# Reading two score banks of the ring with one VectorE instruction

### What is the reference?

```python
q, k, v = (qkv[0], qkv[1], qkv[2])
attn = jnp.einsum('bhnd,bhmd->bhnm', fake_quant(q), fake_quant(k)) * scale
attn = jax.nn.softmax(attn, axis=-1)
out = jnp.einsum('bhnm,bhmd->bhnd', attn, fake_quant(v))
out = out.transpose(0, 2, 1, 3).reshape(B, N, C)
oq = fake_quant(out)
```

### What was edited?

`score_units_read_together` walks the fixed order of units and picks pairs of neighbouring units of scores, of the same image and the same half of its heads, that lie in banks next to each other without wrapping from the third to the first. For such a pair VectorE waits until both banks are filled, takes the maxima of both in one instruction, and frees both banks when it ends. The second unit's own reduction is left out. The rule picks 149 pairs among the 512 units of scores, four or five for each image: for image 4, for instance, heads (2, 3), (5, 6), (9, 10) and (14, 15), numbered by their slots. The three banks become one PSUM tensor. Two heads' columns in the tile of maxima are reached with a stride, and the banks are read in reverse order where the second head's column comes first.

```diff
+def score_units_read_together():
+
+    pairs, last = set(), -2
+    order = sorted(UNIT, key=UNIT.get)
+    for k, (u, v) in enumerate(zip(order, order[1:])):
+        if k > last + 1 and k % BANKS < BANKS - 1 and u[0] == v[0] == "scores" and u[1] == v[1] and u[2] // 8 == v[2] // 8:
+            pairs.add(u[1:])
+            last = k
+    return pairs
+
+
+PAIRS = score_units_read_together()
...
-            pS = [ps(f"pS{a}", [P, 2, N]) for a in range(BANKS)]
+            pS_all = ps("pS", [P, BANKS, 2, N])
+            pS = [pS_all[:, a, :, :] for a in range(BANKS)]
...
                 def reduce(n, c):
-                    h = J * (c // J) + head_of(c)
-                    filled(dve, "scores", n, c)
+
+                    if (n, c - 1) in PAIRS:
+                        return
+                    count = 2 if (n, c) in PAIRS else 1
+                    heads = [J * (e // J) + head_of(e) for e in range(c, c + count)]
+                    bank = UNIT["scores", n, c] % BANKS
+                    filled(dve, "scores", n, c + count - 1)
                     if n >= 2 and c % 8 == 0:
 
                         dve.wait_ge(s_m, 2 * (n - 2) + c // 8 + 1)
-                    nc.vector.tensor_reduce(nm[n % 2][:, :, h], bank_of("scores", n, c)[:, :, :], AXX, ALU.max, negate=True).then_inc(s_free, 1)
-
+                    if count == 1:
+                        o, i_ = nm[n % 2][:, :, heads[0]], pS[bank][:, :, :]
+                    else:
+                        o = nm[n % 2][:, :, min(heads):max(heads) + 1:max(heads) - min(heads)].rearrange("p q u -> p u q")
+                        i_ = pS_all[:, bank:bank + 2, :, :]
+                        if heads[0] > heads[1]:
+                            i_ = i_[:, ::-1, :, :]
+                    nc.vector.tensor_reduce(o, i_, AXX, ALU.max, negate=True).then_inc(s_free, count)
```

### What did one profiled run look like?

How to read it: one execution, slowest core, us unless ns; L and a number is a source line. 1 busy time by engine, 2 the same in 40 slices (tenths; PEclk the granted TensorE clock), 3 DMA queues, 4 the chain that set the end, 5 groups by cost and what they waited for, 6 DMA issues and landing times.

```text
span 853.0 us, 19520 instructions; the slowest of 8 cores (844.8 to 853.0 us)
## 1 busy us (share of the span) xinstructions
PE 812.3 (95%) x7399; PEld 526.3 (62%) x7406; DVE 671.5 (79%) x1476; ACT 528.8 (62%) x685; POOL 430.7 (50%) x592
## 2 busy tenths in 40 slices
PE   5899999998999999999999999999999899999996
PEld 5899999787884333333333333333333478888885
DVE  3777666497999999999999999999997645454434
ACT  3544444597881588888998888888888132332221
POOL 5338433164664745567787875655540413323333
PEclk9999999999999999999999999999999999999999
DMA  8765554069783444234432222212201001112221
GB/s 198 201 189 185 186 186 148 2 232 312 269 306 146 126 143 135 90 135 142 143 116 58 76 88 88 88 56 78 89 14 51 2 27 60 53 38 64 87 63 37
DMA packets 30892, 100.32 MB, mean 118 GB/s; under 512 B 4144, under 2 KB 6320, under 8 KB 30672
## 3 DMA queue, kind: packets, MB, share of 16 engines
q1 hardware_dynamic: 30800, 99.08, 36.0%
HBM read 67.54 MB, written 27.33 MB: 111 GB/s over the span
## 4 chain that ended last, share of the span: by engine, by line
DVE 48%; PE 40%; issue 6%; DMA 4%; ACT 1%; POOL 0%; POOLq 0%; SPq 0%; DVEq 0%; ACTq 0%
DVE neg_max L1177 32%; PE pc L486 16%; PE pA L1618 6%; PE pG L1596 6%; PE pU L1596 6%; DVE qT L1187 2%; DMA xin<-x 2%; DVE K L1220 2%; DVE pair_excess L683 2%; DVE K L1217 2%; DMA qkv_scratch<-vt 2%; DVE qkv_neg_min L671 1%; PE pq L570 1%; DVE vt L665 1%; DVE attn_own L681 1%
## 5 line engine op out<-in xcount | busy, mean ns | idle before, releaser
L1177 DVE TENSOR_REDUCE neg_max<-pS 128x2 f32<-128x512 f32 x512 | 320.3, 699 | 0.5 <-PE pS L980 0.5
L1119 ACT ACTIVATE probs<-pST,exp_scale 128x1024 f32<-128x1024 f32 x256 | 276.0, 1116 | 41.7 <-PE pST L1016 36.9
L1048 PE MATMUL pO<-probs,V 128*32 128x256 f32 x2048 | 163.0, 391 | 0.9 <-ACT ot L1126 0.9
L980 PE MATMUL pS<-K,Q 32*128 32x256 bf16 x518 | 100.3, 273 | 5.7 <-DVE neg_max L1177 1.9
L1422 POOL TENSOR_TENSOR prod_lo<-raw,prod_hi 128x512 fp32r<-128x512 f32 x36 | 46.8, 1301 | 110.8 <-ACT prod_hi L1491 110.8
L993 PE MATMUL pS<-K 128*128 128x256 bf16 x506 | 98.8, 277 | 3.8 <-DVE neg_max L1177 1.9
L1016 PE MATMUL pST<-qT,K 32*128 32x256 bf16 x1024 | 100.0, 272 | 0.0
L980 PEld LDWEIGHTS pS<-K,Q 32*128 32x128 bf16 x518 | 29.0, 92 | 90.9 <-DVE neg_max L1177 46.2
L309 POOL TENSOR_TENSOR gray_lo<-gray,gray_hi 128x516 fp32r<-128x516 f32 x32 | 41.7, 1303 | 83.0 <-ACT gray_hi L348 83.0
L907 POOL TENSOR_SCALAR neg_max_parts<-neg_max 128x16 bf16<-128x16 f32 x64 | 16.6, 260 | 130.6 <-DVE neg_max L1177 130.6
L1507 ACT ACTIVATE K<-pG 128x512 f32<-128x512 f32 x36 | 21.6, 599 | 98.4 <-PE pG L1596 98.4
(11 more groups left out here) (292 smaller groups left out, 1853.6 us busy)
## 6 DMA issues: line engine op xcount, KB each, us to landing
xin<-x SPq DMA_DIRECT2D x32, 768.0 KB, 4.7
raw<-qkv_scratch SPq DMA_DIRECT2D x32, 768.0 KB, 4.7
qkv_scratch<-qk SPq DMA_DIRECT2D x16, 1024.0 KB, 4.6
qkv_scratch<-vt SPq DMA_DIRECT2D x16, 512.0 KB, 5.5
weight_of_expert<-expert_weights_scratch SPq DMA_DIRECT2D x30, 256.0 KB, 3.2
K<-Q SPq DMA_DIRECT2D x64, 64.0 KB, 2.0
gate_raw<-gate_t SPq DMA_DIRECT2D x4, 576.0 KB, 6.0
up_raw<-up_t SPq DMA_DIRECT2D x4, 576.0 KB, 5.5
```

Of the source, the lines that this page charges most:

```text
L980: return nc.tensor.matmul(bank_of("scores", n, c)[:, qt, :], Q[r][rows, g, qt * P:qt * P + P], K[r][rows, g, :], start=True, stop=True)
L1048: last = nc.tensor.matmul(pO[32 * j:32 * j + 32, g % 2, :], V[r][:, kt, 8 * (g // 2) + 2 * j + g % 2, :], pr_[g % 2][:, j, kt, :], start=( ...
L1119: nc.scalar.activation(pr_[g % 2][:, 2 * h2:2 * h2 + 2, :, :], pST[h2][:, :, :, :], ACT.Exp, scale=esc[:, 0:1]).then_inc(s_exp, 1)
L1177: nc.vector.tensor_reduce(nm[n % 2][:, :, h], bank_of("scores", n, c)[:, :, :], AXX, ALU.max, negate=True).then_inc(s_free, 1)
```

### What were the times without the change?

| what | value |
|---|---|
| time, median of 3 runs (lowest to highest) | 851.55 us (850.87 to 852.85) |
| the profiled execution's own time | 854.7 us |
| its span on the slowest core | 853.0 us |
| spans of the 8 cores | 844.8 to 853.0 us |
| granted TensorE clock, mean of each core | 0.994 to 0.997 |
| PE busy over the span | 812.3 us (95%) |
| DVE busy | 671.5 us (79%) |
| ACT busy | 528.8 us (62%) |
| POOL busy | 430.7 us (50%) |

### Faster or slower?

Change in run time: +8.8%.

The changed kernel takes 927.25 us (926.07 to 929.74, 4 runs) against 852.2 us for the kernel before in the same session: a ratio of 1.0877, with a 95% interval of 1.0837 to 1.0918. It is slower by 75 us.

What follows compares the result with a forecast made beforehand. The prediction took VectorE and TensorE, both at their limit in the attention, to bound the kernel. Stalls of 1.3 us an image less 0.5 absorbed, some 23 us over 31 images, led to 873 us, range 850 to 893.

Steps and rivals of the forecast that it cites:

- Both engines are at their limit in the attention, so a stall of either lengthens the time.: Attention stage: VectorE was taken as busy for all of 100 us and TensorE for 97.95, leaving little room for stalls.
- The gain is 0.04 to 0.06 us for a pair, 6 to 9 us in all.: Score reductions on VectorE: a pair in 1.25 us instead of 1.29; 6 to 9 us for 149 pairs if VectorE alone set the pace.
- The late release costs some 23 us net: Ring of three banks: TensorE's stalls, less what it absorbs, lengthen each image by 0.7 to 0.8 us, 23 us over 31.
- The two terms behind the 23 us: TensorE in the attention: stalls of about 1.3 us for an image, of which about 0.5 us can be absorbed.
- From the moment the pair's second bank is filled.: Start of the stall estimate: from then TensorE can fill only the third bank for 1.25 us, stalling 0 to 0.7 us.
- VectorE does not set the pace alone.: Attention stage: TensorE's stalls also count, so VectorE waits instead of gaining; slower by over 0.2% had a chance of 0.81.
- the strongest case: TensorE fills the third bank and waits without harm, VectorE alone sets the pace: 9 us less, 843 us; chance of faster 0.13.

### Why was the prediction right in its direction and wrong in its size?

The prediction was 873 us, within 850 to 893 (its own sum, 23 us on top of 851.55, gives 874.6); measured were 927.25 us. The joint read was made to spare VectorE an instruction's fixed cost, and it makes the kernel slower by 75 us, because a ring of three PSUM banks, which TensorE fills with scores and VectorE reads, is handed over in lumps of two. With 512 single reductions, but with VectorE waiting for both banks of each pair and TensorE getting the first back only after the second was read, the kernel took 929 us, against 854.5 us for the kernel before on the same chip: a ratio of 1.087, where the change itself has 1.0877. That is the whole loss, without the new instruction.

- *Both engines are at their limit in the attention, so a stall of either lengthens the time.* Right. VectorE was busy for 100.00 and TensorE for 97.95 of 100 us; after the change it is 85.77 and 84.24, at a granted clock of 1.00 in both, while an image takes 14.2 instead of 11.8 us.
- *The gain is 0.04 to 0.06 us for a pair, 6 to 9 us in all.* Right for the pair, where nobody waits for it. With a joint read only at 42 such places the time fell by 0.28% (interval 0.07 to 0.48%), which is 0.06 us each, and in the trace of that kernel a pair and two singles took 2.42 us where four singles took 2.48. The two-bank reduction takes 1.22 us; I had estimated 1.25. Of a saving from all 149 the time of the changed kernel shows nothing.
- *The late release costs some 23 us net:* both banks of a pair come free only at the end of the joint read, and TensorE stalls. Right in mechanism, and close: with the late release alone, the reductions single and starting as before, the kernel was slower by 27 us (ratio 1.0317). The two terms behind the 23 us, stalls of 1.3 us for an image and 0.5 us of them absorbed, were not measured apart, so only their difference is borne out.
- *From the moment the pair's second bank is filled.* This is the step that failed. The sum of the cost starts its clock there and takes it for granted that VectorE has lost nothing until then. It has: the first of the two banks is full before, VectorE is often free, and the joint instruction may not begin. With this wait alone put into the kernel before, nothing else changed, the time rose by 35 us (ratio 1.0412). Added to the late release it brought the kernel from 882 to 929 us, 47 us. In the trace of the changed kernel VectorE idles for 14.2 of 100 us, 13.2 of them before the two-bank reductions, 0.40 us each, and only 0.1 us before the single ones. The prediction had the direction right by the late release, which alone makes the kernel slower; the size it missed by what it left out.
- *VectorE does not set the pace alone.* Right. To a gain, of which 843 us was the strongest case, I gave a chance of 0.13. That VectorE shows 100% busy speaks for it at first sight, and it is why the change looks good. But it keeps that only as long as TensorE always has a bank filled for it.

Why the two delays feed each other: VectorE's late start moves the pair's end, and with it the moment when TensorE gets both banks; TensorE then fills them late, and VectorE has only the third bank in the meantime. Of the 75 us, 27 and 35 are what each delay costs alone, and 12 to 13 are left for this. That split is measured; the account of what is left is argued from the timeline, not tested apart.

What a pair costs depends on TensorE's program around it. With a joint read only at 40 pairs that have a product with V between their two fillings and the transposed maxima close behind, the kernel took 39 us more, 0.97 us for each pair; 20 of them are among the 149. One of them shows VectorE idle for 0.38 us and then TensorE for 1.05. With a joint read only at 42 of the 149 that have no such product between, but one right behind the second filling and one behind the next, it took no more than before, with no idle time before any reduction of scores in 100 us. The remaining pairs of the 149 were not priced apart.

The Trainium skill, in "Perfetto Trace Analysis", section "Optimizing Scalar/DVE Operations", says that grouping into larger operations can improve throughput if the engine is saturated. VectorE is saturated in the kernel before, busy for all of 100 us; the 42 pairs at easy places gained 2.4 us, but the 149 lost 75. The section also says that where VectorE is not saturated but causes bubbles on other engines, breaking up its instructions may let work complete sooner. That fits the changed kernel: VectorE is busy for 85.77 of 100 us, TensorE waits 10.7 us for its reductions, and with single reductions again, as in the kernel before, the time is 75 us less. The same section puts the per-instruction overhead of VectorE on PSUM at about 125 ns; 149 spared instructions would by that be worth 19 us as an estimate. The measured saving is 0.06 us for each, half of that figure, and the measurement decides.

### What carries over to other kernels?

Before two reads of a ring are joined, price both handovers, not only the instruction saved: how long the consumer will wait for the last of the buffers that it now needs at once, and how long the producer will wait for the first to come free. In a ring of three, a joint read of two leaves the producer one buffer to work in. Where both engines are near their limit, join only at places where the producer's own order has work for the whole of the joint read and none between the two fillings; here 42 such places gained 0.06 us each, and 40 with a product between the fillings and little work behind lost 0.97 us each.

### What did the runs show of the hardware?

A reduction of 128x1024 elements over two PSUM banks takes 1.22 us and one of 128x512 over a single bank 0.68 (0.70 on the slowest core of the kernel before, 0.68 on its core 0), so the second bank costs 0.54 us, 1.05 ns for each of its 512 elements. That leaves about 0.15 us of fixed time in a single, yet joining two saves only 0.06 us: in the kernel before, four singles that follow each other directly take 2.48 us, so they start 0.60 us apart, and most of the fixed part already overlaps with the neighbour. A pair and two singles in a row take 2.42 us. The mean duration of an instruction, 0.68 us, overstates what leaving one out saves.
